# A macaron transformer layer with a mixture of experts: each expert's second weight matrix split into two parts once and kept in DRAM, the first matrix's parts in its own order, the expert rows transposed as fp32r

## The chip, the cores and the metric

The kernel runs on 1 core of one Trainium2 chip. The metric is the device time of one execution in microseconds (us). The kernel before took 1088.5 us (median of 3 runs, 1086.73 to 1088.76). The profile that is read here is of one execution that took 1086.71 us. Its span, from the first to the last instruction, is 1085.0 us.

## The reference

The input x has 8 sequences of 512 tokens of 128 numbers: 4096 tokens. Three steps follow each other:

```python
x = x + 0.5 * ffn(layernorm(x))
x = x + attention(layernorm(x))          # 16 heads of 8
x = x + 0.5 * ffn(layernorm(x))          # the same weights as the first
# ffn:
logits = xf @ Wg                         # 8 experts
top_vals, top_idx = top_k(logits, 2);  top_w = softmax(top_vals)
h = relu(einsum('td,edf->tef', xf, W1) + b1)          # W1: 8 x 128 x 512
sparse = einsum('te,tef,efd->td', combine, h, W2)     # W2: 8 x 512 x 128
out = sparse + combine @ b2 + relu(xf @ Ws1 + bs1) @ Ws2 + bs2
```

Everything is fp32.

## The kernel before, in words

**The two-part product.** TensorE multiplies the type fp32r in one pass. An fp32 operand is therefore written as a sum: `hi` is the value rounded to fp32r, and `lo` is the value minus `hi`. A product is three matmuls (`product`, lines 294 to 297): hi times hi on line 295, hi of the weights times lo of the data on line 296, lo of the weights times hi of the data on line 297.

**Stages.** (1) Up to about 117 us: the first feed-forward's router, with the shared experts of the 8 blocks of 512 tokens beside it. (2) 118 to 291 us: the first feed-forward's expert blocks. (3) 305 to 835 us: attention, with the router of the second feed-forward beside it. (4) Two shared blocks, then from 864 to 1031 us the expert blocks of the second feed-forward, then the other six shared blocks.

**Sorted rows.** The router gives every token two experts. GpSimd (POOL) writes each token's row with indirect DMAs into the DRAM tensor `xs`, sorted by expert (`pool_scatter`, line 766, 8 DMAs for each block of tokens). SyncE (SP) waits for all of them (line 842) before the first expert block is loaded. `NEX` is 23: each feed-forward has 23 expert blocks of 512 rows.

**One expert block k.** Blocks go through the engines as a pipeline; everything is in two buffers, by `par = k % 2`.
- SP (`load`, lines 808 to 822) reads the block's expert number and row address from SBUF, waits until DVE and POOL have read the buffers of block k-2, and issues three DMAs: W1 (256 KB) into `w1_raw`, the rows (260 KB) into `x_rows_sb`, W2 (256 KB) into `w2_raw`. All three count on one semaphore, `loaded`.
- TensorE (PE, `pe_blocks`) transposes the four 128x128 tiles of the rows of block k+1 after the second quarter of block k (`turn_x`, lines 299 to 304, plain fp32). For each of the four quarters c of the hidden layer it computes `hidden(k, c)` with W1's parts and `output(k-1, c)` with W2's parts: 24 matmuls of 512 columns in a block. After the third quarter it transposes the result of block k-2 (`turn_y`).
- ScalarE (ACT, `act_blocks`) takes bias and relu, writes h_hi, x_hi and the biased result yT.
- VectorE (DVE, `dve_blocks`) makes W1's parts: line 670 writes w1_hi and line 691 w1_lo. W1 lies in SBUF as d, then p, then c (hidden unit = 4p+c). The parts are stored as d, c, p, so each read steps over 16 bytes and each write is contiguous; PE then reads contiguous weights. DVE further makes w2_hi (line 697), x_lo, the four h_lo, the destination rows, and copies the result out of PSUM (line 718), after waiting that the buffer's four stores of block k-2 are done.
- POOL (`pool_blocks`) makes w2_lo (line 787), and then issues four indirect DMAs that store the result rows of block k-3 (line 796).

W1 and W2 are loaded and split again for each of the 46 expert blocks, although there are only 8 experts.

**The router beside the shared blocks.** `beside(k, place)` puts the router's steps for block k+2 between the four quarters of shared block k: DVE normalizes the next block at place 2 (line 607, it waits for POOL's rstd) and computes row numbers at place 3; POOL makes the rstd of block b+2 and then scatters block b. ACT does nothing of the router at places 1 to 3.

**After the expert blocks** SP waits for all stores (line 849) and issues the DMA `picked` (line 855), which begins the combination of results.

The SP queue also fills the attention's 4 MB stack `k_st` with zeros when the load of block 1 is issued (line 830).

Of the kernel before, what the change touches and what calls it, by code (L numbers as in the profile page):

```python
# [12 lines left out]

# [14 lines left out]
P = 128  # L28

# [25 lines left out]
def macaron(nc, x_in, Wq, bq, Wk, bk, Wv, bv, Wo, bo, Wg, W1, b1, W2, b2, Ws1, bs1, Ws2, bs2, out):  # L55
# [39 lines left out]
    with ctx:  # L95
        def sb(name, shape, dt=F32):
            return ctx.enter_context(nc.sbuf_tensor("sb_" + name, shape, dt))

# [7 lines left out]
        ident = sb("ident", [P, P])  # L106
# [79 lines left out]
        wg_in = sem("wg_in"); wg_parts = sem("wg_parts")  # L186
# [7 lines left out]
        for f in range(2):  # L194
# [4 lines left out]
            for kind, group in (("shared", sh), ("expert", ex)):  # L199
                s = sems(f"{kind}{f}", "h_ps relu h_hi h_lo h_used yT rows_ps rows")  # L200
                if kind == "expert":
                    s |= sems(f"{kind}{f}", "result w1_hi w1_lo w2_hi w2_lo x_ps x_hi x_lo")
                    s["loaded"] = sem2(f"loaded_{kind}{f}")
                    s["stored"] = sem2(f"stored_{kind}{f}")
                group.append(s)
        at = sems("att", "init biased stats mv var rstd xn nmax_parts s_ps s_read st_ps probs pv_ps ctx_raw rden "
# [4 lines left out]
        qk_out = sem("qk_out"); stack_const = sem("stack_const"); stack_zero = sem("stack_zero")  # L211
# [10 lines left out]
        H_BANK, O_BANK, T_BANK, Y_BANK = 0, 4, 6, 7  # L222

# [69 lines left out]
        def pe_blocks(pe, s, count, routed, beside=None, lo=0, after=None):  # L293
# [28 lines left out]
            def output(k, par, c):  # L322
# [21 lines left out]
            def body(k, par, half):  # L344
                for c in range(FC):
# [4 lines left out]
                    if exists(k - 1 - lo, count - lo):  # L350
                        output(k - 1, 1 - par, c)
# [231 lines left out]
        def dve_route(dve):  # L583
# [11 lines left out]
            def beside(k, place):  # L595
# [20 lines left out]
            dve.wait_ge(x_first, 16)  # L616
# [12 lines left out]
        def dve_shared_weights(dve):  # L629
# [5 lines left out]
            dve.wait_ge(dve_const, 8)  # L635
# [30 lines left out]
        def dve_blocks(dve, s, count, routed, beside=None, lo=0):  # L666
            def w1(k, par, half):
                dve.wait_ge(s["loaded"][par], 48 * (half + 1))
                wait(dve, s["h_ps"], FC * (k - 1))
                dve.tensor_copy(w1_hi[:, par, :, :], w1_raw[:, par, :].rearrange("d (p c) -> d c p", c=FC))\  # L670
                   .then_inc(s["w1_hi"], 1)

            def results(k, par, half):
# [15 lines left out]
            def w1_low(k, par):  # L689
                dve.wait_ge(s["w1_hi"], k + 1)  # L690
                dve.tensor_tensor(w1_lo[:, par, :, :], w1_raw[:, par, :].rearrange("d (p c) -> d c p", c=FC),
                                  w1_hi[:, par, :, :].bitcast(F32), ALU.subtract).then_inc(s["w1_lo"], 1)

            def w2(k, par, half):
                dve.wait_ge(s["loaded"][par], 48 * (half + 1))
                wait(dve, s["h_used"], FC * (k - 1))
                dve.tensor_copy(w2_hi[:, par, :, :].rearrange("p c d -> p (c d)"), w2_raw[:, par, :])\  # L697
                   .then_inc(s["w2_hi"], 1)
# [85 lines left out]
        def pool_blocks(pool, s, count):  # L784
            def w2(k, par):
                pool.wait_ge(s["w2_hi"], k + 1)
                pool.tensor_tensor(w2_lo[:, par, :, :].rearrange("p c d -> p (c d)"), w2_raw[:, par, :],  # L787
                                   w2_hi[:, par, :, :].rearrange("p c d -> p (c d)").bitcast(F32), ALU.subtract)\
                    .then_inc(s["w2_lo"], 1)

# [16 lines left out]
        def sp_blocks(sp, s, f, count):  # L807
            def load(k, par, half):
# [4 lines left out]
                wait(sp, s["w2_lo"], k - 1)  # L813
# [621 lines left out]
```

## Time and profile before

| what | value |
|---|---|
| median of 3 runs | 1088.5 us (1086.73 to 1088.76) |
| profiled execution | 1086.71 us, span 1085.0 us, mean granted TensorE clock 0.937 |
| PE busy | 943.5 us (87%) |
| DVE busy | 851.7 us (78%) |
| ACT busy | 696.3 us (64%) |
| POOL busy | 460.0 us (42%) |
| DMA | 109.54 MB, mean 101 GB/s |

A share of busy time is a mean over stages. PE is the matmul side, PEld the weight loads, which overlap with matmuls. A matmul's printed duration contains its pipeline; what it costs in a row of matmuls is the distance from one start to the next. In square brackets a timeline gives the idle time ahead of an instruction and what ended it; "issue" is time in which the profile shows nothing that was waited for. "<-" stands between what is written and what is read.

### The profile page before, as it was taken

Reading aid. Unit: us, or ns where it says so; the run is one execution under the profiler, and the core shown is the slowest. Engines: PE = TensorE matmul, PEld = TensorE weight load, DVE = VectorE, ACT = ScalarE, POOL = GpSimd, SP = SyncE. Lnnn points to the kernel's source line nnn. Section 1 sums busy time; section 2 is a strip of 40 time slices with the busy share of each in tenths; the row PEclk is TensorE's granted clock in tenths of the full one; section 3 lists DMA queues with packets and bytes.
Section 4 is the critical chain, followed back from the end, with each engine's and each line's share of the span. In section 5 each row is a group of like instructions: output and inputs, shape, how many; then the busy total and the mean of one; then the engine's idle time right before and its main releaser. Section 6 shows DMA issues by size and latency. Waiting matters only on the chain. (4 is left out here: it accounts for less than half of the span.)

```text
span 1085.0 us, 19281 instructions
## 1 busy us (share of the span) xinstructions
PE 943.5 (87%) x4864; PEld 618.3 (57%) x4864; DVE 851.7 (78%) x2149; ACT 696.3 (64%) x1232; POOL 460.0 (42%) x457
## 2 busy tenths in 40 slices
PE   3788589999617999999998899999996789999995
PEld 2567377777403445555554455555543567777774
DVE  6877469999528878888887888898963589999868
ACT  0457378888510676666665566766673478888784
POOL 4777238888721102011413204130304518888830
PEclk9999789999855999999999899999997789999998
DMA  7113644445214213130414014131100445454335
GB/s 181 48 48 129 229 127 155 155 155 156 75 61 137 78 35 114 36 112 21 133 36 125 28 35 132 33 100 36 56 3 21 144 121 156 155 155 155 101 102 157
DMA packets 88997, 109.54 MB, mean 101 GB/s; under 512 B 14616, under 2 KB 52632, under 8 KB 88920
## 3 DMA queue, kind: packets, MB, share of 16 engines
q1 hardware_dynamic: 78936, 88.09, 26.9%
q0 software_dynamic: 9984, 20.60, 5.7%
q8 instruction: 27, 0.44, 0.2%
q14 instruction: 50, 0.41, 0.1%
HBM read 62.41 MB, written 41.45 MB: 96 GB/s over the span
## 5 line engine op out<-in xcount | busy, mean ns | idle before, releaser
L1099 DVE TENSOR_REDUCE sb_nmax<-banks 128x1 f32<-128x512 f32 x512 | 331.4, 681 | 40.8 <-PE banks L938 33.4
L1037 ACT ACTIVATE sb_probs<-banks 128x512 f32<-128x512 f32 x320 | 179.3, 605 | 123.6 <-PE banks L947 119.0
L947 PE MATMUL banks<-sb_xb,sb_xT 128*128 128x512 f32 x512 | 228.5, 451 | 2.7 <-ACT sb_probs L1037 2.3
L938 PE MATMUL banks<-sb_xT,sb_xb 128*128 128x512 f32 x512 | 212.6, 423 | 18.3 <-DVE sb_nmax L1099 10.7
L796 POOL DMA_INDIRECT expert_rows<-sb_y_rows,sb_result_i x184 | 196.1, 1066 | 50.5 <-issue 49.6
L707 DVE TENSOR_TENSOR sb_h_lo<-banks,sb_h_hi 128x512 fp32r<-128x512 f32 x248 | 165.8, 687 | 44.6 <-ACT sb_h_hi L410 43.2
L947 PEld LDWEIGHTS banks<-sb_xb,sb_xT 128*128 128x128 f32 x512 | 96.0, 189 | 128.6 <-ACT sb_probs L1037 76.2
L410 ACT ACTIVATE sb_h_hi<-banks 128x512 fp32r<-128x512 f32 x248 | 148.8, 600 | 13.3 <-PE banks L297 1.3
L404 ACT ACTIVATE banks<-banks,sb_b_col 128x512 f32<-128x512 f32 x184 | 122.7, 667 | 26.4 <-PE banks L297 14.0
L938 PEld LDWEIGHTS banks<-sb_xT,sb_xb 128*128 128x128 f32 x512 | 99.4, 195 | 56.5 <-DVE sb_nmax L1099 36.5
L773 POOL DMA_INDIRECT sorted_rows<-sb_y_rows,sb_row_i x64 | 62.5, 976 | 93.8 <-DVE sb_row_i L542 76.5
L959 PE MATMUL banks<-sb_probs,sb_v_st 128*32 128x512 f32 x640 | 101.8, 604 | 0.2
L1037 ACT ACTIVATE sb_w_raw<-banks 128x512 f32<-128x512 f32 x128 | 73.1, 597 | 39.0 <-PE banks L947 35.1
L471 POOL TENSOR_SCALAR sb_vare<-sb_mv 128x4 f32<-128x4 f32 x24 | 5.6, 232 | 212.6 <-DVE sb_mv L464 212.5
L295 PE MATMUL banks<-sb_xb,sb_w_hi 128*128 128x512 f32 x184 | 85.9, 467 | 6.7 <-DVE sb_xb L702 4.2
L787 POOL TENSOR_TENSOR sb_w_lo<-sb_w_raw,sb_w_hi 128x512 fp32r<-128x512 f32 x46 | 59.9, 1303 | 62.6 <-DVE sb_w_hi L697 61.7
L773 POOL DMA_INDIRECT sorted_rows<-sb_xn,sb_row_i x64 | 63.1, 986 | 28.2 <-issue 17.9
L296 PE MATMUL banks<-sb_xb,sb_w_hi 128*128 128x512 f32 x184 | 74.0, 402 | 0.0
L297 PE MATMUL banks<-sb_xb,sb_w_lo 128*128 128x512 f32 x184 | 73.9, 402 | 0.0
L297 PE MATMUL banks<-sb_h_hi,sb_w_lo 128*128 128x512 f32 x184 | 72.7, 395 | 0.0
L295 PE MATMUL banks<-sb_h_hi,sb_w_hi 128*128 128x512 f32 x184 | 72.7, 395 | 0.0
L296 PE MATMUL banks<-sb_h_lo,sb_w_hi 128*128 128x512 f32 x184 | 72.0, 391 | 0.0
(177 smaller groups left out, 1723.5 us busy)
## 6 DMA issues: line engine op xcount, KB each, us to landing
sb_w_raw<-in_L_ffn_W_dram SPq DMA_DIRECT2D x92, 256.0 KB
sb_x_rows<-sorted_rows SPq DMA_DIRECT2D x46, 260.0 KB
sb_picked<-expert_rows SPq DMA_DIRECT2D x16, 512.0 KB, 4.6
sb_xb<-q_stacks SPq DMA_DIRECT2D x32, 192.0 KB
sb_xT<-k_stacks SPq DMA_DIRECT2D x128, 48.0 KB
sorted_rows<-sb_no_tokens SPq DMA_DIRECT2D x16, 260.0 KB, 2.7
sb_xT<-sb_probs SPq DMA_DIRECT2D x4, 1024.0 KB, 9.9
q_stacks<-sb_qk_hi SPq DMA_DIRECT2D x14, 256.0 KB
```

Source lines behind the costliest of these rows:

```text
L295: pe.matmul(o, wh, xh, start=first, stop=False)
L296: pe.matmul(o, wh, xl, start=False, stop=False)
L297: return pe.matmul(o, wl, xh, start=False, stop=last)
L404: act.activation(bank[:, H_BANK + c, :], bank[:, H_BANK + c, :], ACT.Relu, bias=bias)\
L410: act.activation(h_hi[:, c, :], bank[:, H_BANK + c, :], ACT.Copy).then_inc(s["h_hi"], 1)
L707: dve.tensor_tensor(h_lo[:, c, :], bank[:, H_BANK + c, :], h_hi[:, c, :].bitcast(F32), ALU.subtract)\
L773: pool.indirect_dma_start(xs, bass.IndirectOffsetOnAxis(ap=row_i[:, QT * b + t, j:j + 1], axis=0), rows[:, t, :], None).then_inc(s["scatte ...
L796: pool.indirect_dma_start(ys, bass.IndirectOffsetOnAxis(ap=result_i[:, par, j:j + 1], axis=0), y_rows[:, par, j, 0:D], None).then_inc(s["s ...
L938: pe.matmul(bank[:, S_BANK + third(par, j), :], q_st[:, g, qt * P:(qt + 1) * P], k_st[:, g, r, :], start=True, stop=True).then_inc(at["s_p ...
L947: pe.matmul(bank[:, ST_BANK + third(par, s), :], k_st[:, g, r, kt * P:(kt + 1) * P], q_st[:, g, :], start=True, stop=True).then_inc(at["st ...
L1037: act.activation(ring(s), bank[:, ST_BANK + third(par, s), :], ACT.Exp).then_inc(at["probs"], 1)
L1099: dve.tensor_reduce(nmax[:, g % 2, r:r + 1, qt], bank[:, S_BANK + third(par, j):S_BANK + third(par, j) + 1, :], AX.X, ALU.max, negate=True ...
```

## The change

- Once, beside the shared blocks 0 to 3 of the first feed-forward, W2 of two experts each is split: SP loads it (256 KB), ACT writes the high part, DVE the low part, SP stores both side by side (512 KB) in the DRAM tensor `w2_kept`. SP issues the load of expert e only when ACT has finished the high part of e-1.
- In an expert block W2's two parts come by one DMA of 512 KB, under a wait and a semaphore of their own, one step behind the block's other two DMAs. DVE's line 697 and POOL's line 787 are gone.
- W1's parts lie in W1's own order (d, p, c): DVE reads and writes contiguously, PE reads its weights with a step of 4 elements (16 bytes).
- `x_rows` and the identity matrix for `turn_x` are fp32r.
- Some semaphores are merged (`x_first` now counts x and Wg; constants of DVE and POOL; `stack_const`).

```diff
+    w2_kept = nc.dram_tensor("w2_parts", (E, P, 2 * F), F32, kind="Internal").ap()
-        w1_hi = sb("w1_hi", [P, 2, FC, P], F32R); w1_lo = sb("w1_lo", [P, 2, FC, P], F32R)
-        w2_hi = sb("w2_hi", [P, 2, FC, P], F32R); w2_lo = sb("w2_lo", [P, 2, FC, P], F32R)
-        x_rows_sb = sb("x_rows", [P, 2, SUB, W])
+        w1_hi = sb("w1_hi", [P, 2, P, FC], F32R); w1_lo = sb("w1_lo", [P, 2, P, FC], F32R)
+        w2_parts = sb("w2_parts", [P, 2, 2, FC, P], F32R)
+        x_rows_sb = sb("x_rows", [P, 2, SUB, W], F32R)
+        w2_whole = (w1_raw[:, 0], w2_raw[:, 0])
+        def w2_split_at(k):
+            return (2 * k, 2 * k + 1) if 0 <= 2 * k < E else ()
             def turn_x(k, par, half):
-                pe.wait_ge(s["loaded"][par], 48 * (half + 1))
+                pe.wait_ge(s["loaded"][par], 32 * (half + 1))
-                    mm = pe.transpose(bank[:, T_BANK, j * P:(j + 1) * P], x_rows_sb[:, par, j, 0:D], ident[:, :])
+                    mm = pe.transpose(bank[:, T_BANK, j * P:(j + 1) * P].bitcast(F32R), x_rows_sb[:, par, j, 0:D], ident_r[:, :])
-                    wh, wl, xh, xl = w1_hi[:, par, c, :], w1_lo[:, par, c, :], xb_hi[:, par, :], xb_lo[:, par, :]
+                    wh, wl, xh, xl = w1_hi[:, par, :, c], w1_lo[:, par, :, c], xb_hi[:, par, :], xb_lo[:, par, :]
-                    wh, wl = w2_hi[:, par, c, :], w2_lo[:, par, c, :]
+                    wh, wl = w2_parts[:, par, 0, c, :], w2_parts[:, par, 1, c, :]
                     if c == 0:
-                        pe.wait_ge(s["w2_lo"], k + 1)
+                        pe.wait_ge(s["w2_in"][par], 16 * (half + 1))
@@ act, beside the shared blocks
+                if place == 2:
+                    for e in w2_split_at(k):
+                        act.wait_ge(w2_whole_in, 16 * (e + 1))
+                        wait(act, w2_stored, 16 * (e - 1))
+                        act.activation(w2_parts[:, e % 2, 0, :, :].rearrange("p c d -> p (c d)"), w2_whole[e % 2], ACT.Copy)\
+                           .then_inc(w2_high, 1)
@@ dve, beside the shared blocks
                 elif place == 2 and b + 1 < NSH:
                     norm(b + 1)
+                    for e in w2_split_at(k):
+                        dve.wait_ge(w2_high, e + 1)
+                        dve.tensor_tensor(w2_parts[:, e % 2, 1, :, :].rearrange("p c d -> p (c d)"), w2_whole[e % 2],
+                                          w2_parts[:, e % 2, 0, :, :].rearrange("p c d -> p (c d)").bitcast(F32),
+                                          ALU.subtract).then_inc(w2_low, 1)
@@ dve_blocks
-                dve.tensor_copy(w1_hi[:, par, :, :], w1_raw[:, par, :].rearrange("d (p c) -> d c p", c=FC))\
+                dve.tensor_copy(w1_hi[:, par, :, :].rearrange("d p c -> d (p c)"), w1_raw[:, par, :])\
-                dve.tensor_tensor(w1_lo[:, par, :, :], w1_raw[:, par, :].rearrange("d (p c) -> d c p", c=FC),
-                                  w1_hi[:, par, :, :].bitcast(F32), ALU.subtract).then_inc(s["w1_lo"], 1)
-            def w2(k, par, half):
...
+                dve.tensor_tensor(w1_lo[:, par, :, :].rearrange("d p c -> d (p c)"), w1_raw[:, par, :],
+                                  w1_hi[:, par, :, :].rearrange("d p c -> d (p c)").bitcast(F32), ALU.subtract)\
@@ pool_blocks
-            def w2(k, par):
-                pool.wait_ge(s["w2_hi"], k + 1)
...
@@ sp_blocks
                 wait(sp, s["w1_lo"], k - 1)
-                wait(sp, s["w2_lo"], k - 1)
...
-                sp.dma_start(w2_raw[:, par, :], W2[bass.ds(e, 1), :, :].rearrange("o (p c) d -> (o p) (c d)", c=FC))\
-                  .then_inc(s["loaded"][par], 16)
+            def load_w2(k, par):
...
+                wait(sp, s["h_used"], FC * (k - 1))
...
+                sp.dma_start(w2_parts[:, par, :, :, :].rearrange("p h c d -> p (h c d)").bitcast(F32),
+                             w2_kept[bass.ds(e, 1), :, :].rearrange("o p f -> (o p) f")).then_inc(s["w2_in"][par], 16)
             def body(k, par, half):
-                load(k, par, half)
+                if exists(k, count):
+                    load(k, par, half)
+                if exists(k - 1, count):
+                    load_w2(k - 1, 1 - par)
@@ sync, after the padding rows
+            for e in range(E + 1):
+                if e < E:
+                    wait(sp, w2_low, e - 1)
+                    wait(sp, w2_high, e)
+                    sp.dma_start(w2_whole[e % 2], W2[e].rearrange("(p c) d -> p (c d)", c=FC)).then_inc(w2_whole_in, 16)
+                if e > 0:
+                    sp.wait_ge(w2_low, e)
+                    wait(sp, w2_stored, 16 * (e - 1))
+                    sp.dma_start(w2_kept[e - 1], w2_parts[:, (e - 1) % 2, :, :, :].rearrange("p h c d -> p (h c d)").bitcast(F32))\
+                      .then_inc(w2_stored, 16)
```

## Rows read from the trace of the kernel before

**Rows 1.** Busy time by engine in two stretches: two looped blocks, and block 3 to 4

```profile
core 0: us, PE busy (x) PEld busy (x) DVE busy (x) ACT busy (x) POOL busy (x), PEclk, DMA share, GB/s
187.30:200.72 13.42, 13.39 (x65) 10.15 (x63) 12.89 (x24) 11.59 (x21) 11.22 (x11) 1.00 0.49 157
147.46:153.86 6.40, 6.40 (x33) 5.29 (x32) 6.04 (x13) 5.63 (x11) 0.61 (x2) 1.00 0.41 126
```

**Rows 2.** Timeline of POOL, one looped block (start us, us, instruction)

```profile
187.55 1.32 POOL L787 TENSOR_TENSOR sb_w_lo<-sb_w_raw,sb_w_hi 128x512 fp32r<-128x512 f32 x1
...
194.34 1.30 POOL L787 TENSOR_TENSOR sb_w_lo<-sb_w_raw,sb_w_hi 128x512 fp32r<-128x512 f32 x1
```

**Rows 3.** Waits of SP's queue (in total us, times, longest)

```profile
SPq L219 <- POOL sb_w_lo L787: 63.5, 21, 3.3
```

**Rows 4.** Timeline of PE: expert-row transposes of both feed-forwards, and matmuls behind one

```profile
160.34 0.60 PE L303 MATMUL banks<-sb_ident,sb_x_rows 128*128 128x128 f32 x4
160.69 0.47 PE L295 MATMUL banks<-sb_xb,sb_w_hi 128*128 128x512 f32 x1
161.01 0.39 PE L296 MATMUL banks<-sb_xb,sb_w_hi 128*128 128x512 f32 x1
161.23 0.39 PE L297 MATMUL banks<-sb_xb,sb_w_lo 128*128 128x512 f32 x1
...
274.90 0.60 PE L303 MATMUL banks<-sb_ident,sb_x_rows 128*128 128x128 f32 x4
...
893.68 0.60 PE L303 MATMUL banks<-sb_ident,sb_x_rows 128*128 128x128 f32 x4
...
1015.01 0.63 PE L303 MATMUL banks<-sb_ident,sb_x_rows 128*128 128x128 f32 x4
```

**Rows 5.** Groups by line and shape (busy us, mean ns, idle before): DVE's weight splits

```profile
L691 DVE TENSOR_TENSOR sb_w_lo<-sb_w_raw,sb_w_hi 128x512 fp32r<-128x512 f32 x46 | 48.9, 1063 | 0.1
L670 DVE CAST sb_w_hi<-sb_w_raw 128x512 fp32r<-128x512 f32 x46 | 47.1, 1024 | 11.9 <-DMA sb_w_raw<-in_L_ffn_W_dram 11.8
L697 DVE CAST sb_w_hi<-sb_w_raw 128x512 fp32r<-128x512 f32 x46 | 19.3, 420 | 0.0
L638 DVE TENSOR_TENSOR sb_ws_lo<-sb_w_raw,sb_ws_hi 128x512 fp32r<-128x512 f32 x1 | 0.7, 678 | 0.0
```

**Rows 6.** Timeline of PE: two router matmuls of 8 columns on 128x128 fp32r weights

```profile
45.67 0.25 PE L237 MATMUL banks<-sb_wg_lo,sb_xT 128*128 128x8 f32 x1
45.78 0.25 PE L238 MATMUL banks<-sb_wg_hi,sb_xT 128*128 128x8 f32 x1
```

**Rows 7.** The page's costliest groups: ACT's 128x512 copy

```profile
L410 ACT ACTIVATE sb_h_hi<-banks 128x512 fp32r<-128x512 f32 x248 | 148.8, 600 | 13.3 <-PE banks L297 1.3
```

**Rows 8.** DMA issues (KB each, median us to landing): a lone load of 256 KB

```profile
sb_X<-in_L_attn_x_dram SPq DMA_DIRECT2D x1, 256.0 KB, 2.9
```

**Rows 9.** Timeline of DVE in the router stage and at its end: idle in brackets

```profile
61.09 1.34 DVE L479 TENSOR_SCALAR sb_xn<-sb_X,sb_mv,sb_rstd 128x128 f32<-128x128 f32 x4 [2.15 <-POOL sb_rstd L473]
...
72.68 1.34 DVE L479 TENSOR_SCALAR sb_xn<-sb_X,sb_mv,sb_rstd 128x128 f32<-128x128 f32 x4 [2.46 <-POOL sb_rstd L473]
...
84.27 1.34 DVE L479 TENSOR_SCALAR sb_xn<-sb_X,sb_mv,sb_rstd 128x128 f32<-128x128 f32 x4 [1.55 <-POOL sb_rstd L473]
...
122.44 0.62 DVE L670 CAST sb_w_hi<-sb_w_raw 128x512 fp32r<-128x512 f32 x1 [7.64 <-DMA sb_w_raw<-in_L_ffn_W_dram]
```

**Rows 10.** End of the first expert stage: timelines of PE, POOL and SP

```profile
290.57 1.09 PE L341 MATMUL banks<-sb_ident,sb_yT 128*128 128x128 f32 x4 [2.02 <-DVE sb_y_rows L718]
...
302.47 0.95 POOL L796 DMA_INDIRECT expert_rows<-sb_y_rows,sb_result_i  x1 [0.30 <-issue]
...
304.72 0.94 SPq L855 DMA_DIRECT2D sb_picked<-expert_rows  x2
```

**Rows 11.** The chain that ended last, at the end of the second expert stage

```profile
1031.67 3.25 issue
1035.09 0.59 DVE sb_y_rows L718
```

More of the change, by code:

```diff
@@ L14 @@
+import math
 from contextlib import ExitStack
@@ L28 @@
 P = 128
+FIRST_BYTE = 16512
 def wait(eng, sem, value):
@@ L95, in macaron, with sb_over @@
     with ctx:
+        at_byte, sizes = {}, [FIRST_BYTE]
         def sb(name, shape, dt=F32):
+            at_byte[name] = sum(sizes)
+            size = (2 if dt == BF16 else 4) * math.prod(shape[1:])
+            sizes.append((size + 31) // 32 * 32)
             return ctx.enter_context(nc.sbuf_tensor("sb_" + name, shape, dt))
+        def sb_over(name, shape, dt, over):
+            return nc.alloc_sbuf_tensor_at("sb_" + name, shape, dt, offset=at_byte[over])
         def sem(name):
@@ L155, in macaron @@
         yT = sb("yT", [P, 2, BLK]); y_rows = sb("y_rows", [P, 2, SUB, W])
-        xa = x_rows_sb
+        xa = sb_over("xa", [P, 2, SUB, W], F32, "x_rows")
         xr = y_rows
-        xrT_hi, xrT_lo = (w1_hi[:, p, :, :].rearrange("p c n -> p (c n)") for p in range(2))
+        xrT_hi, xrT_lo = (w1_hi[:, p, :, :].rearrange("p n c -> p (n c)") for p in range(2))
         picked = sb("picked", [P, 2, QT, 2, D])
@@ L201, in macaron @@
                 if kind == "expert":
-                    s |= sems(f"{kind}{f}", "result w1_hi w1_lo w2_hi w2_lo x_ps x_hi x_lo")
-                    s["loaded"] = sem2(f"loaded_{kind}{f}")
+                    s |= sems(f"{kind}{f}", "result w1_hi w1_lo x_ps x_hi x_lo")
+                    s["loaded"] = sem2(f"loaded_{kind}{f}"); s["w2_in"] = sem2(f"w2_in_{kind}{f}")
                     s["stored"] = sem2(f"stored_{kind}{f}")
                 group.append(s)
-        at = sems("att", "init biased stats mv var rstd xn nmax_parts s_ps s_read st_ps probs pv_ps ctx_raw rden "
+        at = sems("att", "biased stats mv var rstd xn nmax_parts s_ps s_read st_ps probs pv_ps ctx_raw rden "
                          "nmaxT_ps nmaxT turn_ps turned ctxT_ps ctxT o_ps added v_ps v xT_ps xT q_ps q k_ps k "
@@ L320, in hidden, with output @@
                 product(bank[:, H_BANK + c, :], wh, wl, xh, xl, True, True).then_inc(s["h_ps"], 1)
-            def output(k, par, c):
+            def output(k, par, half, c):
                 if routed:
-                    wh, wl = w2_hi[:, par, c, :], w2_lo[:, par, c, :]
+                    wh, wl = w2_parts[:, par, 0, c, :], w2_parts[:, par, 1, c, :]
                     if c == 0:
-                        pe.wait_ge(s["w2_lo"], k + 1)
+                        pe.wait_ge(s["w2_in"][par], 16 * (half + 1))
                 else:
@@ L350, in body @@
                     if exists(k - 1 - lo, count - lo):
-                        output(k - 1, 1 - par, c)
+                        output(k - 1, 1 - par, half - 1 + par, c)
                     if c == 1 and routed and exists(k + 1, count):
@@ L614, in beside @@
                     dve_gates(dve, s)
-            dve.wait_ge(x_first, 16)
+            dve.wait_ge(x_first, 32)
             stats(0)
@@ L667, in w1 @@
             def w1(k, par, half):
-                dve.wait_ge(s["loaded"][par], 48 * (half + 1))
+                dve.wait_ge(s["loaded"][par], 32 * (half + 1))
                 wait(dve, s["h_ps"], FC * (k - 1))
-                dve.tensor_copy(w1_hi[:, par, :, :], w1_raw[:, par, :].rearrange("d (p c) -> d c p", c=FC))\
+                dve.tensor_copy(w1_hi[:, par, :, :].rearrange("d p c -> d (p c)"), w1_raw[:, par, :])\
                    .then_inc(s["w1_hi"], 1)
@@ L690, in w1_low @@
                 dve.wait_ge(s["w1_hi"], k + 1)
-                dve.tensor_tensor(w1_lo[:, par, :, :], w1_raw[:, par, :].rearrange("d (p c) -> d c p", c=FC),
-                                  w1_hi[:, par, :, :].bitcast(F32), ALU.subtract).then_inc(s["w1_lo"], 1)
-            def w2(k, par, half):
[L695 to L698, printed above, removed]
+                dve.tensor_tensor(w1_lo[:, par, :, :].rearrange("d p c -> d (p c)"), w1_raw[:, par, :],
+                                  w1_hi[:, par, :, :].rearrange("d p c -> d (p c)").bitcast(F32), ALU.subtract)\
+                   .then_inc(s["w1_lo"], 1)
             def x_lo(k, par):
@@ L818, in load @@
                   .then_inc(s["loaded"][par], 16)
-                sp.dma_start(x_rows_sb[:, par, :, :], xs[rows_k, :].rearrange("(s p) d -> p s d", p=P))\
+                sp.dma_start(x_rows_sb[:, par, :, :].bitcast(F32), xs[rows_k, :].rearrange("(s p) d -> p s d", p=P))\
                   .then_inc(s["loaded"][par], 16)
-                sp.dma_start(w2_raw[:, par, :], W2[bass.ds(e, 1), :, :].rearrange("o (p c) d -> (o p) (c d)", c=FC))\
-                  .then_inc(s["loaded"][par], 16)
+            def load_w2(k, par):
+                at_k = slice(k, k + 1) if isinstance(k, int) else bass.ds(k, 1)
+                e = sp.value_load(blk_e[0:1, at_k], min_val=0, max_val=E - 1)
+                wait(sp, s["h_used"], FC * (k - 1))
+                alone(sp)
+                sp.dma_start(w2_parts[:, par, :, :, :].rearrange("p h c d -> p (h c d)").bitcast(F32),
+                             w2_kept[bass.ds(e, 1), :, :].rearrange("o p f -> (o p) f")).then_inc(s["w2_in"][par], 16)
             def body(k, par, half):
-                load(k, par, half)
+                if exists(k, count):
+                    load(k, par, half)
+                if exists(k - 1, count):
+                    load_w2(k - 1, 1 - par)
                 if s is ex[0] and isinstance(k, int) and k == 1:
@@ L842, in sp_blocks @@
                 sp.wait_ge(rt[f]["scattered"][p], 16 * 2 * NT // 2)
-            steps(sp, 0, count, 2, 2 + (count - 2) // 2 * 2, body)
+            sp.wait_ge(w2_stored, 16 * E)
+            steps(sp, 0, count + 1, 2, 2 + (count - 2) // 2 * 2, body)
         def sp_pick(sp, f, b, par):
@@ L1348, in _ @@
                                base=0, pattern=[[1, P]], channel_multiplier=-1).then_inc(pool_const, 1)
[L1349 to L1351 removed]
+            pool.memset(v_st[:, :, :, :, :], 0.0).then_inc(pool_const, 1)
+            pool.wait_ge(pool_const, POOL_CONSTS + 1)
+            pool.memset(v_st[:, :, :, :, HD], 1.0).then_inc(pool_const, 1)
             pool_route(pool)
@@ L1410 @@
 POOL_CONSTS = 11
-DVE_CONSTS = 10
+DVE_CONSTS = 11
 _INS = ["L0_attn_x", "L0_attn_Wq", "L0_attn_bq", "L0_attn_Wk", "L0_attn_bk", "L0_attn_Wv", "L0_attn_bv",
```

42 lines of the change are left out of this document (17 added, 25 removed).

## The prediction

> **What bounds the kernel now.** I read the busy time in stretches first, then each engine's timeline, then the waits. In two looped expert blocks of 13.42 us PE is busy for 13.39, DVE for 12.89, ACT for 11.59 and POOL for 11.22 [rows 1]. By these shares PE is the bound. The period says otherwise. The transposes of the rows of block 5 start at 160.34 and those of block 22 at 274.90, so a block takes (274.90 − 160.34)/17 = 6.74 us; in the second feed-forward it is (1015.01 − 893.68)/18 = 6.74 [rows 4]. The same work of PE took 6.40 us a little earlier, when POOL had only 0.61 us to do [rows 1]. So PE can do a block in 6.40. What sits at 6.74? On POOL the split on line 787 begins at 187.55 and again at 194.34, 6.8 us later, and what lies between is the four stores, which follow without a wait [rows 2]. SP's queue shows the link: it waits for POOL's line 787 for 63.5 us in the first feed-forward, up to 3.3 at a time [rows 3]. The circle is: POOL's split, SP's load of the block after next, PE's transposes of it. POOL needs 1.30 (the split) + about 5.44 (four stores) = 6.74. "PE busy" hides the wait, because a matmul that is stretched by it counts as busy.
>
> **W2 kept in two parts.** In a block this removes line 697 from DVE (0.42 [rows 5]) and line 787 from POOL (1.30 to 1.32 [rows 2]). POOL falls to 5.44 a block. The next bound is PE with 6.40; ACT has 11.59/2 = 5.8 and DVE 12.89/2 = 6.45, less what follows [rows 1].
>
> **W1's parts in W1's order, on DVE.** Line 691 falls from 1.063 to the 0.678 of the same operation read contiguously (line 638), line 670 from a mean of 1.024 to line 697's 0.420 [rows 5]. With line 697 gone DVE saves 0.385 + 0.604 + 0.42 = 1.4 us a block and comes to about 5.0, off the path.
>
> **W1's parts, on PE.** The weights are now read at a step of 16 bytes; no row of before has such a load, so I bound it. Contiguous: two router matmuls of 8 columns start 0.11 us apart [rows 6], and since 8 columns are nothing, that is one load of 128 columns. Lower end for the new one: also 0.11, if the step is free. DVE shows what the step costs another reader: the cast took 0.62 with it, when POOL did not disturb [rows 9], against 0.420 without [rows 5], 0.39 ns an element; the subtraction 1.063 against 0.678, 0.75 ns an element [rows 5]. Times 128 that is 0.05 or 0.10. The upper end from these rows is therefore 0.21; higher ones are a rival below. A matmul of 512 columns takes 161.23 − 161.01 = 0.22 to 0.23 [rows 4] and loads run beside the matmul before. So I take 0.21, nearest to a subtraction of this very tensor, and it is hidden in all but two places a block: the first matmul behind `turn_x` and behind `turn_y`. There the load is exposed already: 160.69 to 161.01 is 0.32, 0.10 above the norm [rows 4]. Cost +0.10 × 2 = +0.20 a block.
>
> The Trainium skill speaks against this step ("SBUF — State Buffer", the box on SBUF cachelines): lines of 16 bytes need at least two hits each, and every access here goes to a new one. DVE's rows agree in sign, and whether the weight loader pays more than DVE is the slower rival below.
>
> **The transposes as fp32r.** The four take 160.69 − 160.34 = 0.35 us, 0.0875 each, now [rows 4]. Bounds: at worst each is paced by its weight load, 0.11 instead of 0.0875, +0.09 a block (+4 over 46); at best they shrink to nothing, −0.35 (−16). The nearest row is the present one, I take 0.
>
> **Period and the two loops.** New period 6.40 + 0.20 = 6.60, against POOL's 5.44 and DVE's 5.0. That is −0.14 × 17 = −2.4 in the first and −0.14 × 18 = −2.5 in the second loop.
>
> **The new transfers.** A block moves 256 KB more: (157 × 13.42 + 524)/13.2 = about 200 GB/s where the engines showed a share of 0.49 at 157 GB/s [rows 1], thus about 0.62. On SP the W2 load of block k−1 stands behind load k, and waits for the hidden parts of block k−2, which ACT and PE have read by then; behind it load k+1 is queued. A lone 256 KB took 2.9 us from issue to landing [rows 8], 512 KB perhaps 4, in a period of 6.6, and now load k+1 no longer waits for POOL, which frees up to 3.3 [rows 3]. I cost it at nothing; without that cover each late block would cost PE what the transfer is late, 1 us × 46 at most. The 4 MB of zeros (line 830) go through the same queue once, as before; W2 behind them and no longer in front changes the start by under 1 us either way.
>
> **The split beside the shared blocks.** Four times two experts. ACT adds 2 × 0.60 [rows 7]. But the load of expert e is issued only after the high part of e−1, so the second of a pair makes ACT wait for a whole lone load: 2.9 [rows 8] + about 0.3 of hand-over. Together 4.4 us in which ACT delivers no h; some 0.4 of it was idle, so I take 4.0 × 4 = 16 us inserted. DVE's low parts (0.678 each [rows 5]) fall into the same time, as it waits for ACT. What absorbs it: DVE waits for POOL's rstd in three blocks, 2.15 + 2.46 + 1.55 = 6.2, and 7.64 for the first expert load, which is timed by POOL's scatters and not by the shared blocks [rows 9]. Cover 13.8, net +2.2. Bounds: 0, if the scatter chain alone sets the start, to +7, if only the last idle covers half of what comes in the last blocks. The stores of `w2_kept` (512 KB) and the merged semaphores wait for things long done: 0.
>
> **The ends of the stages.** The first stage's end is POOL's backlog: PE's last `turn_y` stands at 290.57, but POOL's last store is at 302.47 and the DMA `picked` at 304.72 [rows 10]. With POOL's 5.44 against 6.6 no backlog is left: rows of block 22 ready at about 291.3 + 5.4 of stores + 1.0 of landing gives 297.7, −7.0. In the second stage DVE's last copy waits 3.25 for a store to free its buffer [rows 11]; this goes, and 0.4 of what follows: −3.7.
>
> **Sum.** +2.2 − 2.4 − 7.0 − 2.5 − 3.7 = −13.4. Against the profiled execution's own 1086.7 (1085.0 span and 1.7 around it) that is 1073.3; this execution lies 1.8 below the median of 1088.5, so 1075.0 against the median. Own range 1069 to 1080: the load's step at half its price and the splits at 0 (−3.5 − 2.2), or the splits at +7 (+4.8).
>
> **Rivals.** *Slower: the weight load doesn't fit under a matmul.* Twelve loads a block read W1's parts, 12 × 46 = 552. As soon as one takes over 0.229 us, PE pays the difference 552 times, and the gain of 13.5 us is gone from 0.229 + 13.5/552 = 0.253 us on. With four times the contiguous load, if every element fetched a whole 16-byte line at the pace of four, 0.44 us: (0.44 − 0.229) × 552 = +116, 1191. With three times, 0.33: +56, 1131. For it: the step costs DVE 50 to 60% [rows 5, 9]. Against it: by the same share the load would be 0.17, well under. Chance 0.18.
>
> *The step is free* to the loader: period 6.40, another −0.20 × 35 = −7, 1068; with cheaper transposes down to 1064. For it: 0.11 per load is 0.86 ns an element, slow enough to hide a line change. Chance 0.17.
>
> *The splits cost more than is covered.* If ACT's stalls also delay PE's transposes for the router, POOL's scatters come late by the same amount and the cover of 7.64 [rows 9] disappears: 16 − 6.2 = +10 instead of +2.2, 1083; more if PE, idle for 4 us four times, is granted the lower clock for a while (the mean is 0.937 now). Chance 0.12, up to 1088.
>
> *POOL isn't the bound*, and the period of 6.74 is PE's with loop overheads: only the ends gain, 1080. Against it: the 6.40 of [rows 1] and the waits of SP [rows 3]. It lies in the forecast's range and shares its chance of 0.53 with it.
>
> **How the numbers follow.** Forecast 0.53, slower rival 0.18, free step 0.17, dear splits 0.12. A measurement of this kernel can tell some 0.2%, 2.2 us, from no change. Faster: 0.53 + 0.17 + 0.07 of the splits' case; the rest of that, 0.05, is the same; slower 0.18. The range runs from 1064 (cheap transposes with a free step) to 1092 (dear splits and a load slightly above 0.229), which leaves out most of the slower rival.
>
> **What would show it.** Right: in two looped blocks starts of `turn_x` 6.60 apart and POOL with idle time; SP without a wait on POOL; first matmuls behind the transposes 0.40 apart; line 670 at 0.42, line 691 at 0.68; `picked` at about 7 us behind PE's last `turn_y`; DVE's idle before its first expert cast near 0 to 4 instead of 7.64; ACT waiting about 2.9 for a DMA at four places. Wrong: matmuls of `hidden` over 0.24 apart while those of `output` stay at 0.23 (the slower rival); a new wait of PE for `w2_parts` or of DVE for `w1_raw` in the loop (transfers not hidden); a start of block 0 over 5 us later.

## The result, and the profile after

The change makes the kernel slower by half a percent: 1091.35 us median (1087.65 to 1097.45, 20 runs) against 1086.83 for the kernel before, a ratio of 1.0048 (95% interval 1.0036 to 1.0059). One of the 20 executions of the kernel before was slow (1355.59 us); the median includes it, the ratios compare fast executions alone. Repeated beside other kernels the ratio was 1.0033 (1.0019 to 1.0047). The forecast was 1075.0, faster. The profiled execution after has a span of 1086.1 us, 1.1 above that of before; the rest of the 4.5 us between the medians is not in this profile; the end of the part on the prediction says what is known of it.

Busy time by engine, in the stretch of the looped blocks that was shown of before [rows 1]:

```profile
core 0: us, PE busy (x) PEld busy (x) DVE busy (x) ACT busy (x) POOL busy (x), PEclk, DMA share, GB/s
187.30:200.72 13.42, 13.42 (x66) 11.96 (x65) 10.35 (x23) 11.82 (x21) 7.88 (x9) 1.00 0.68 203
```

POOL is relieved as forecast (11.22 to 7.88) and DVE too (12.89 to 10.35). PE is busy without a gap, and PEld, the weight loads, rose from 10.15 to 11.96 for nearly the same number of loads. That column is where part of the loops' gain went.

PE's timeline after, transposes of the expert rows (line 323) of blocks 0, 1, 2, 3, 5, 8, 9 and 22, and of blocks 4 and 22 in the second feed-forward, with matmuls behind those of block 8 [rows 4]:

```profile
124.97 0.50 PE L323 MATMUL banks<-sb_ident_r,sb_x_rows 128*128 128x128 f32 x4
130.59 0.67 PE L323 MATMUL banks<-sb_ident_r,sb_x_rows 128*128 128x128 f32 x4
143.63 0.75 PE L323 MATMUL banks<-sb_ident_r,sb_x_rows 128*128 128x128 f32 x4 [6.95 <-DMA sb_x_rows<-sorted_rows]
...
152.25 0.46 PE L323 MATMUL banks<-sb_ident_r,sb_x_rows 128*128 128x128 f32 x4
...
165.59 0.46 PE L323 MATMUL banks<-sb_ident_r,sb_x_rows 128*128 128x128 f32 x4
...
185.61 0.46 PE L323 MATMUL banks<-sb_ident_r,sb_x_rows 128*128 128x128 f32 x4
185.91 0.60 PE L315 MATMUL banks<-sb_xb,sb_w_hi 128*128 128x512 f32 x1
186.34 0.40 PE L316 MATMUL banks<-sb_xb,sb_w_hi 128*128 128x512 f32 x1
186.58 0.40 PE L317 MATMUL banks<-sb_xb,sb_w_lo 128*128 128x512 f32 x1
186.82 0.40 PE L315 MATMUL banks<-sb_h_hi,sb_w_parts 128*128 128x512 f32 x1
...
188.32 0.40 PE L316 MATMUL banks<-sb_xb,sb_w_hi 128*128 128x512 f32 x1
...
192.30 0.46 PE L323 MATMUL banks<-sb_ident_r,sb_x_rows 128*128 128x128 f32 x4
...
279.08 0.46 PE L323 MATMUL banks<-sb_ident_r,sb_x_rows 128*128 128x128 f32 x4
...
895.51 0.46 PE L323 MATMUL banks<-sb_ident_r,sb_x_rows 128*128 128x128 f32 x4
...
1015.68 0.46 PE L323 MATMUL banks<-sb_ident_r,sb_x_rows 128*128 128x128 f32 x4
```

The period is (279.08 − 165.59)/17 = 6.676 in the first loop and (1015.68 − 895.51)/18 = 6.676 in the second, where it was 6.74. The four transposes take 0.30 (185.61 to 185.91) instead of 0.35. The first matmul behind them now takes 186.34 − 185.91 = 0.43 instead of 0.32. All the other matmuls stand a little further apart too, those on W2's parts included. From 188.32 to the transposes of block 9 at 192.30 there are 17 in a row, (192.30 − 188.32)/17 = 0.234. Before, there were 15 in a row between these two lines, (147.46 − 144.02)/15 = 0.229:

```profile
144.02 0.39 PE L295 MATMUL banks<-sb_h_hi,sb_w_hi 128*128 128x512 f32 x1
...
147.46 0.60 PE L303 MATMUL banks<-sb_ident,sb_x_rows 128*128 128x128 f32 x4
```

The weight loads by line (count, busy us, mean ns), on W1's parts first and on W2's last:

```profile
L316 PEld LDWEIGHTS banks<-sb_xb,sb_w_hi 128*128 128x128 f32 x184 | 59.1, 321 | 0.5
L317 PEld LDWEIGHTS banks<-sb_xb,sb_w_lo 128*128 128x128 f32 x184 | 57.2, 311 | 0.7
L315 PEld LDWEIGHTS banks<-sb_h_hi,sb_w_parts 128*128 128x128 f32 x184 | 35.1, 191 | 0.5
```

A load at a step of 16 bytes prints 0.31 to 0.32 us, a contiguous one 0.19. The printed figure contains a latency (contiguous loads can follow each other every 0.11 [rows 6]), but the difference of 0.12 is real: where a load is exposed, the matmul behind it comes 0.11 later. My estimate for the pace of such a load is 0.11 + 0.12 = 0.23, just the time of the matmul that should hide it; no run has such loads in a row.

SP's timeline, and the chain that ended last, around the rows of block 2. Line 854 is the zeros:

```profile
125.74 4.74 SPq L854 DMA_DIRECT2D sb_xT<-sb_probs  x4
133.68 0.35 SPq L832 DMA_DIRECT2D sb_w_raw<-in_L_ffn_W_dram  x1
134.23 1.07 SPq L834 DMA_DIRECT2D sb_x_rows<-sorted_rows  x1
```

```profile
134.23 9.36 DMA sb_x_rows<-sorted_rows
```

The same place before: PE's wait for block 2, and the stretch from block 2's transposes to block 3's, before and then after.

```profile
139.69 1.12 PE L303 MATMUL banks<-sb_ident,sb_x_rows 128*128 128x128 f32 x4 [5.41 <-DMA sb_w_raw<-in_L_ffn_W_dram]
```

```profile
139.69:147.46 7.77, 7.77 (x29) 6.37 (x29) 4.74 (x8) 5.36 (x9) 0.70 (x1) 0.76 0.06 21
```

```profile
143.63:152.25 8.62, 8.62 (x28) 7.13 (x29) 3.81 (x7) 5.45 (x10) 0.00 (x0) 0.66 0.26 79
```

The end of the first expert stage after, on DVE (the copies of the result rows of blocks 20 and 21), POOL (the first and the last of the last twelve stores) and SP [rows 10]:

```profile
290.74 0.68 DVE L744 COPY sb_y_rows<-banks 128x512 f32<-128x512 f32 x1
292.35 0.68 DVE L744 COPY sb_y_rows<-banks 128x512 f32<-128x512 f32 x1
```

```profile
292.23 0.96 POOL L814 DMA_INDIRECT expert_rows<-sb_y_rows,sb_result_i  x1 [1.42 <-DVE sb_y_rows L744]
...
306.11 0.96 POOL L814 DMA_INDIRECT expert_rows<-sb_y_rows,sb_result_i  x1 [0.30 <-issue]
```

```profile
308.36 0.94 SPq L880 DMA_DIRECT2D sb_picked<-expert_rows  x2
```

Before, block 20's copy and POOL's first store of these rows were:

```profile
286.40 0.68 DVE L718 COPY sb_y_rows<-banks 128x512 f32<-128x512 f32 x1
```

```profile
288.59 0.96 POOL L796 DMA_INDIRECT expert_rows<-sb_y_rows,sb_result_i  x1 [0.31 <-issue]
```

After, POOL idles for 1.42 us and then issues twelve stores without a gap. Counted from block 22's transposes, the copy starts at 11.5 before and 11.7 after, the first of the twelve stores at 13.7 and 13.15. So only about 0.5 us of this end was a backlog of POOL; the rest is three blocks' stores behind one late copy.

At the end of the second stage DVE's last copy waits for a store to free its buffer. It waited 3.25 [rows 11], and now:

```profile
1031.04 3.89 issue
1035.10 0.59 DVE sb_y_rows L744
```

Where the 1.1 us of the two profiles come from, by differences of the same rows in both: first transposes 124.97 against 122.48, +2.5; from there to block 5, 40.6 against 37.9, +2.8; the first loop −1.1; from block 22's transposes to `picked` 29.3 against 29.8, −0.5; `picked` to the second stage's first transposes, which the change doesn't touch, −2.0 (in the profiles of the 14 kernels of this case the stretch takes 560.5 to 564.1, so the −2.0 lies within the scatter); the second stage to block 22 −0.9, of which its loop −1.2; the rest +0.4.

### The profile page after: what moved, and what is told of

Read it like the earlier page. It is cut to its first block, busy times and chain, and to the rows that moved or that the text cites. A ratio compares the mean times of both kernels' runs of the same rounds, so it can differ in the third digit from the quotient of the medians.

```text
span 1086.1 us, 19483 instructions
## 1 busy us (share of the span) xinstructions
PE 947.9 (87%) x4864; PEld 656.3 (60%) x4864; DVE 804.9 (74%) x2112; ACT 699.5 (64%) x1240; POOL 382.7 (35%) x411
## 4 chain that ended last, share of the span: by engine, by line
PE 71%; DVE 8%; issue 6%; DMA 5%; POOL 4%; ACT 3%; SPq 2%; DVEq 0%; ACTq 0%; POOLq 0%
PE banks L972 12%; PE banks L984 10%; PE banks L963 10%; PE banks L315 10%; PE banks L317 9%; PE banks L316 9%; POOL sorted_rows L797 2%; DVE sb_nmax L1124 2%; PE banks L361 2%; PE banks L1032 1%; POOL expert_rows L814 1%; DVE sb_X L784 1%; PE banks L1011 1%; PE banks L323 1%; PE banks L250 1%
## 5 line engine op out<-in xcount | busy, mean ns | idle before, releaser
L814 POOL DMA_INDIRECT expert_rows<-sb_y_rows,sb_result_i x184 | 178.4, 969 | 188.2 <-DVE sb_y_rows L744 143.9
L315 PE MATMUL banks<-sb_xb,sb_w_hi 128*128 128x512 f32 x184 | 92.7, 504 | 6.0 <-DVE sb_xb L728 5.8
L316 PE MATMUL banks<-sb_xb,sb_w_hi 128*128 128x512 f32 x184 | 75.3, 409 | 0.0
L315 PE MATMUL banks<-sb_h_hi,sb_w_parts 128*128 128x512 f32 x184 | 73.5, 400 | 0.0
L317 PE MATMUL banks<-sb_h_hi,sb_w_parts 128*128 128x512 f32 x184 | 73.5, 399 | 0.0
L316 PE MATMUL banks<-sb_h_lo,sb_w_parts 128*128 128x512 f32 x184 | 72.9, 396 | 0.0
L984 PE MATMUL banks<-sb_w_raw,sb_v_st 128*32 128x512 f32 x256 | 68.2, 612 | 0.0
```

Source lines behind the costliest of these rows:

```text
L315: pe.matmul(o, wh, xh, start=first, stop=False)
L316: pe.matmul(o, wh, xl, start=False, stop=False)
L317: return pe.matmul(o, wl, xh, start=False, stop=last)
L814: pool.indirect_dma_start(ys, bass.IndirectOffsetOnAxis(ap=result_i[:, par, j:j + 1], axis=0), y_rows[:, par, j, 0:D], None).then_inc(s["s ...
L984: mm = pe.matmul(heads(bank, r, RP)[:, CTX_BANK, :], v_st[:, par, kt, g * R + r, :], ring(R * q + r), start=kt == 0, stop=kt == QT - 1)
```

## The experiments

Where it isn't said otherwise, "below the changed kernel" is against its median of 1091.35 us.

**1. W1's parts contiguous again.** The changed kernel with

```diff
-w1_hi = sb("w1_hi", [P, 2, P, FC], F32R)
-wh, wl = w1_hi[:, par, :, c], w1_lo[:, par, :, c]
+w1_hi = sb("w1_hi", [P, 2, FC, P], F32R)
+wh, wl = w1_hi[:, par, c, :], w1_lo[:, par, c, :]
```

and DVE reading W1 at a step, as before.

> Only W1's parts are put back in the order d, c, p (DVE reads at a step, PE reads weights contiguously). Theory 'weights': the step costs PE 0.43 - 0.32 = 0.11 us at two places a block and about 0.006 us in each of the twelve matmuls that stand on W1's parts, 0.29 in all, so the loop's period falls from 6.675 to 6.39-6.45 us and the time by 35 x 0.25 = 9 us against the changed kernel. Rival 'transfers': the W2 transfer queued one step behind and the denser DMA traffic set 6.675; then the period stays within 0.05 and so does the time within 2 us. Rival 'DVE': with 1.0 us a block back on DVE (9.9 of 13.0 busy now) DVE becomes the bound; period 6.5 to 6.7 and DVE without idle time.

1081.91 us, ratio 0.995 (0.9932 to 0.9968): 9.4 below the changed kernel, as the theory of the weights said, although the period is not quite there: transposes at 165.01 (block 5) and 275.62 (block 22) give 6.507, above the 6.39 to 6.45 of that theory. The rest is the third theory in small. Timelines of PE and DVE in this run:

```profile
194.26 0.40 PE L317 MATMUL banks<-sb_h_hi,sb_w_parts 128*128 128x512 f32 x1
194.77 0.49 PE L315 MATMUL banks<-sb_xb,sb_w_hi 128*128 128x512 f32 x1
```

```profile
193.57 1.06 DVE L722 TENSOR_TENSOR sb_w_lo<-sb_w_raw,sb_w_hi 128x512 fp32r<-128x512 f32 x1
```

PE wants the next block's low part at 194.26 + 0.23 = 194.49 and DVE has it at 193.57 + 1.06 = 194.63. With the load of the weights behind it PE starts at 194.77: 0.3 us lost in every other block. Where DVE isn't late, in the first blocks, a block takes 6.33 on PE:

```profile
152.36 0.46 PE L323 MATMUL banks<-sb_ident_r,sb_x_rows 128*128 128x128 f32 x4
158.69 0.46 PE L323 MATMUL banks<-sb_ident_r,sb_x_rows 128*128 128x128 f32 x4
165.01 0.46 PE L323 MATMUL banks<-sb_ident_r,sb_x_rows 128*128 128x128 f32 x4
```

So the step of 16 bytes costs PE 6.676 − 6.33 = 0.34 us a block.

**2. Plain fp32 transposes.** The changed kernel with `x_rows_sb` and the identity matrix as fp32 in `turn_x`.

> Only the transposes of expert rows are put back to plain fp32. They took 0.35 us before and 0.30 after (four). If that is their whole effect: period 6.675 + 0.05 = 6.725, time +2 us. If they cost or give nothing in place: within 0.5 us of the changed kernel.

1091.21 us, 1.0048 (1.0028 to 1.0069); period 6.73 (168.29 to 282.71). The 0.05 us a block is there in the period; the 2 us that were expected of it don't show between the medians (0.1 apart). The fp32r transposes are worth 0.05 a block and no more.

**3. Strided weights in the kernel before.**

> The kernel before with W1's parts in W1's own order and nothing else. Theory 'weights': POOL (6.74 a block) still bounds the loop, PE needs 6.40 + 0.29 = 6.69 and hides behind it, so the period stays 6.74 to 6.76 and the time within 2 us of before. DVE loses about 1 us of work a block to no effect. Rival: DVE was part of the bound (12.89 of 13.42 busy); then the period falls below 6.7.

1087.16 us, 1.0 (0.9986 to 1.0014), period 6.75 (160.31 to 275.06). PE's floor with the step (6.73, experiment 2) and POOL's 6.74 are equal, so the layout costs nothing there. DVE, 12.40 us busy in 13 before (187 to 200), had 10.63 here and nothing came of it. But since PE alone needs 6.73, this run can't tell whether DVE was part of the bound before.

**4. W2 kept in two parts, and nothing else.**

> W2 kept in two parts alone: W1's parts contiguous and the transposes plain fp32, as before. Theory 'weights': period 6.40 to 6.50, so 35 x 0.28 = 10 us below before in the loops, less 5 us for the later start (the splits beside the shared blocks and the queue behind the zeros): about 5 us faster than before. Rival 'transfers': no faster than the changed kernel.

1082.35 us, 0.9958 (0.9943 to 0.9973), 4.5 below before, period (277.43 − 166.47)/17 = 6.53, a little above the expected 6.50. From block 3 to block 5 a block takes 6.40 here and 6.73 in experiment 2. The two kernels differ in W1's layout alone, which so costs 0.33. W2's part of the change alone is a gain, W1's layout takes it back. The rival of the transfers falls with it: the 512 KB transfers are all here.

**5. The zeros late.** `k == 1` becomes `k == count - 1` in SP's `body`.

> The changed kernel with the 4 MB of zeros issued at the last expert block of the first stage instead of at block 1; the work is the same. Theory 'queue': in the changed kernel the rows of block 2 take 9.36 us to land behind the zeros, and blocks 1 to 3 start 13.04 and 8.62 us apart instead of 6.7. Without them the three intervals become 6.0 to 7 us and the time falls by 7 to 9 us. Rival: the zeros then collide with the last W2 transfers and the stores, the start of the combination moves back by as much: within 2 us.

1085.21 us, 0.998 (0.9964 to 0.9997), 6 below the changed kernel, a little under the 7 to 9 expected. PE's transposes of blocks 0 to 3:

```profile
126.12 0.51 PE L323 MATMUL banks<-sb_ident_r,sb_x_rows 128*128 128x128 f32 x4 [0.20 <-DMA sb_x_rows<-sorted_rows]
131.74 0.67 PE L323 MATMUL banks<-sb_ident_r,sb_x_rows 128*128 128x128 f32 x4
137.67 0.45 PE L323 MATMUL banks<-sb_ident_r,sb_x_rows 128*128 128x128 f32 x4
143.78 0.46 PE L323 MATMUL banks<-sb_ident_r,sb_x_rows 128*128 128x128 f32 x4
```

The intervals are 5.6, 5.9 and 6.1, and block 22's transposes come 8.5 us earlier (270.61). But `picked` is issued at 304.07, only 4.3 earlier: both theories hold, one at each end. The zeros stand ahead of block 22's W2 on SP's queue, which takes 12.23 us to land, and PE waits 6.37 for it. From the chain that ended last:

```profile
274.91 12.23 DMA sb_w_parts<-w_parts
```

**6. The loads of W2 in pairs.** ACT waits for both of a pair, and SP issues both as soon as the pair before is split.

```diff
-act.wait_ge(w2_whole_in, 16 * (e + 1))
+act.wait_ge(w2_whole_in, 32 * (e // 2 + 1))
-wait(sp, w2_low, e - 1); wait(sp, w2_high, e)
+wait(sp, w2_low, e // 2 * 2)
```

> The changed kernel with both experts' loads of a pair issued together, one shared block ahead, so that ACT waits for no DMA between the two. Theory 'stall': ACT's four waits of 2.9 to 3.0 us go, POOL's last scatter comes 2 to 3 us earlier (117.6 now, 114.6 before), and so does the first expert block: 2 to 3 us faster. Rival: the start is held by POOL's chain for another reason and the time stays within 1 us.

1086.4 us, 0.9996 (0.9984 to 1.0007). The first transposes come at 123.00, 2.0 us earlier, and POOL's last scatter starts at 115.51 instead of 117.58, so the stall did set the start. (In the kernel before it starts at 113.68; the 114.6 of the expectation is its end.) Only 1.1 of it is left at block 5 (164.49), because block 2 then waits longer behind the zeros, and the span is only 0.8 shorter (1085.3). The median is 4.9 below the changed kernel, more than the 2 to 3 expected; the profile doesn't show where.

**7. The result rows earlier.** DVE's `rows(k - 2)` stands before the fourth `h_low` instead of behind it.

> The changed kernel with DVE's copy of the result rows of block k-2 before the fourth h_lo of block k instead of behind it. Theory 'drain': the end of an expert stage is the last three blocks' twelve stores, 12 x 1.263 = 15.2 us on POOL, which follow the copy of block 20's rows, and that stands behind the last h_lo in DVE's order. The copy comes 1.5 to 2.3 us earlier, so the stage ends as much earlier, twice: 3 to 4 us in all. Rival 'POOL backlog', on which the prediction rested: POOL has no idle time ahead of these stores, so nothing moves (under 0.5 us).

1084.84 us, 0.9986 (0.9976 to 0.9996). With block 22's transposes in place (279.10) DVE copies block 20's rows at 289.03 instead of 290.74, and `picked` is issued at 306.66 instead of 308.36: 1.7 for 1.7. The span is 3.5 shorter (1082.6), as the drain theory says for two stages, and the median 6.5, more than it says. The backlog theory falls.

**8. Experiments 1, 5, 6 and 7 together,** with DVE's cast of W1 moved ahead of the first `h_low`.

> W1's parts contiguous, the zeros late, the W2 loads in pairs, the rows earlier, and DVE's cast of W1 ahead of the block's first h_lo, so that line 722 no longer ends after PE wants it (0.3 us in every other block of the run with contiguous parts). If the parts add up: 9 + 8 + 2.5 + 3.5 and 0.13 x 35 = 4.5, 27 us below the changed kernel, 1063 to 1066. If they hide each other (zeros against the start, rows against the drain): 1070 to 1075.

1069.14 us, 0.9841 (0.9827 to 0.9854), between the two expectations and in neither. The period is 6.44, and the collision at the end (experiment 5) is still in it.

**9. The changed kernel again.**

> The changed kernel itself once more, as the reference for the runs beside it. 1088 to 1095 us, 0.2 to 0.7% slower than before, if its median of 1091.35 holds on this occasion too.

1089.9 us, 1.0033 (1.0019 to 1.0047); transposes of blocks 5 and 22 at 165.72 and 279.21, the same profile as the first.

**10. The zeros behind the last W2 transfer** (`k == count`), otherwise as 8.

> As the version with all parts, with the zeros issued one step later still, behind the last W2 transfer. Theory 'collision': in the run with the zeros at the last block they stood ahead of block 22's W2 on SP's queue and held its pipeline back, 4.2 of the 8.5 us that the start had won. Behind it they only meet the stores: 3 to 4 us below the version with all parts, about 1065.5. Rival: the stores suffer as much, within 1 us.

1064.42 us, 0.9794 (0.978 to 0.9807), 4.7 below experiment 8: the collision. `picked` follows block 22's transposes by 29.2 us again, where it was 34.9 in experiment 8.

**11. A step of 8 bytes.** The one edit to the changed kernel is the layout: `w1_hi` becomes `[P, 2, 2, P, 2]`, DVE reads W1 as "d (p a c) -> d a p c" with two neighbours c, PE reads `w1_hi[:, par, c // 2, :, c % 2]`.

> The changed kernel with W1's parts stored in two halves, so that PE's weights stand 8 bytes apart instead of 16 and DVE reads two neighbours at a time. If what costs PE is that every weight lies in a 16-byte line of its own (the Trainium skill, SBUF - State Buffer, the box on SBUF cachelines), two weights a line load at the contiguous pace: printed loads 0.19 instead of 0.31 us, period 6.35 to 6.5. If any step costs in proportion, the loads print about 0.25 and the period is 6.50 to 6.60. If only contiguity counts, 0.31 and 6.675.

1078.09 us, 0.9922 (0.9907 to 0.9936), 11.8 below the changed kernel of the same occasion (experiment 9). Weight loads, and DVE's two operations, by line:

```profile
L316 PEld LDWEIGHTS banks<-sb_xb,sb_w_hi 128*128 128x128 f32 x184 | 37.0, 201 | 3.3
L317 PEld LDWEIGHTS banks<-sb_xb,sb_w_lo 128*128 128x128 f32 x184 | 36.6, 199 | 7.2
L315 PEld LDWEIGHTS banks<-sb_h_hi,sb_w_parts 128*128 128x128 f32 x184 | 34.8, 189 | 7.0
L722 DVE TENSOR_TENSOR sb_w_lo<-sb_w_raw,sb_w_hi 128x512 fp32r<-128x512 f32 x46 | 31.4, 682 | 0.1
L701 DVE CAST sb_w_hi<-sb_w_raw 128x512 fp32r<-128x512 f32 x46 | 20.0, 435 | 5.8 <-DMA sb_x_rows<-sorted_rows 5.7
```

The load is nearly as fast as a contiguous one (0.20 against 0.19), DVE pays nothing for reading two neighbours at a time (0.68 and 0.43, as contiguously), and the period is (273.87 − 164.87)/17 = 6.41. That is 0.08 above the 6.33 of contiguous weights with the same transposes (experiment 1), where 16 bytes cost 0.34. (PE's 6.40 of [rows 1] contains the slower fp32 transposes.) So neither the cost in proportion to the step nor contiguity as such survives, but the pairs aren't quite free to PE. The Trainium skill ("SBUF — State Buffer", the box on SBUF cachelines) says that a 16-byte line needs at least two accesses for full bandwidth. DVE's 0.68 and 1.06 agree with it; on PE most of the cost goes (0.34 to 0.08), not all.

**12. Experiment 10 with this layout.**

> As c1, with the 8-byte halves in place of contiguous parts. DVE gets back part of the 1.0 us a block that the 16-byte reads cost. If the load is free at 8 bytes and DVE's tardiness was the last wait in the loop: period 6.35 in both loops, 35 x 0.07 = 2 us below c1. If the load isn't free at 8 bytes: as much above c1 as the period says (0.1 us = 3.5 us).

1061.63 us, 0.9777 (0.9761 to 0.9792): 2.8 below experiment 10, 25 below before. The period is 6.40, not the 6.35 that was expected of a free load. Against experiment 10's 6.44 and 6.43 that makes about 1.1 us in the two loops; where the rest of the 2.8 comes from stays open.

## Why the prediction went wrong

**The bound: right, but it hid a coincidence.** POOL held the loop at 6.74: from 160 to 275 us it waited for nothing that the profile shows. PE can do 6.40. Every run that relieves POOL relieves DVE too, so DVE's share in the 6.74 isn't measured by itself. The prediction's price for the layout put PE at 6.60. It is 6.676.

**"It is hidden in all but two places a block": the step that failed in the loops.** The layout was to cost 0.20 a block and costs 0.33 (experiments 2 and 4). The two exposed loads were sized well: 0.43 against the 0.42 that follows from [rows 4], 0.22 a block in all. The remaining 0.11 or so is in the 22 other matmuls, which stand 0.234 apart instead of 0.229, although their loads were to be hidden. The prediction took the load as 0.21, from DVE's price of the step, and put nothing there; by my estimate it paces at 0.23, with no room under a matmul. The transposes, taken as 0, gave 0.05 back: 6.40 + 0.33 − 0.05 = 6.68. In the sum −4.9 became −2.2. The slower rival named a load too long for its matmul, but it charged only the twelve matmuls on W1's parts with the excess over 0.229, which makes (0.23 − 0.229) × 552 = 0.6 us, where some 35 × 0.11 = 3.9 were lost. Why the matmuls on W2's parts moved apart as well isn't shown.

**"No backlog is left": the term that failed most.** The ends of the stages were to bring −7.0 and −3.7; they brought −0.5 and +0.4 (the latter with the last six shared blocks in it). [Rows 10] show POOL without a gap and I read all of it as backlog. Only 0.5 was. The rest is order: DVE copies block 20's rows behind its last `h_lo`, the twelve stores of three blocks (12 × 1.263 = 15.2 us) follow, and DVE's copy of block 22 must wait until block 20's stores have freed the buffer. For the same reason the wait of [rows 11] didn't go, as the prediction had it, but went from 3.25 to 3.89. The rows that would have told are DVE's last three copies of result rows, all behind the stage's last `h_lo`. Experiment 7 shows it.

**"Under 1 us either way": the zeros.** From block 0 to block 5 the changed kernel loses 2.8 us. The load of block 2 was already late behind the 4 MB: PE idled 5.41 us for it before, and 6.95 now. Some 1.2 of the 2.8 are between the transposes of blocks 1 and 2, this wait. Another 0.9 are behind it: block 2 to 3 takes 8.62 instead of 7.77, at a granted clock of 0.66 instead of 0.76 (a mixture of the two levels, 1.2 and 2.4 GHz), after the longer idle time. The rest is the layout and the start. Experiment 5 shows the place to be worth 8.5 us at the start; part of that the kernel before had to pay as well.

**The splits: right in size, by another path.** +2.2 was forecast for the first transposes and +2.5 came, ACT's four waits lasted 2.9 to 3.0 us, and experiment 6 takes 2.0 back. But POOL's scatters were to stay where they were, and they didn't. Last scatter before, last scatter after, and what POOL and ACT waited for after:

```profile
113.68 0.96 POOL L773 DMA_INDIRECT sorted_rows<-sb_xn,sb_row_i  x1 [0.30 <-issue]
```

```profile
117.58 0.96 POOL L797 DMA_INDIRECT sorted_rows<-sb_xn,sb_row_i  x1 [0.30 <-issue]
```

```profile
POOL sorted_rows L797 <- DVE sb_row_i L568: 4.7, 3, 2.2
ACT sb_w_parts L395 <- DMA sb_w_raw<-in_L_ffn_W_dram: 11.9, 4, 3.0
```

The last scatter starts 3.9 us later, because DVE's row numbers come late, which POOL never waited for before. This is what the rival of the dear splits described, in small. That the start moved by 2.5 only is partly luck: in the eight profiles with this split the first transposes start between 124.97 and 127.78.

**DVE, POOL, transposes.** Lines 701 and 722 print 0.43 and 0.68 as forecast; POOL has idle time; the transposes gave 0.05 a block where 0 was taken.

The sum by its terms: +2.5 +2.8 −1.1 −0.5 −2.0 −0.9 +0.4 is +1.1 on the spans (before rounding), against −13.4. What stays open is the rest of the difference of medians: executions of the changed kernel lie 10 us apart, and its profiled one is among the shortest. The layout isn't the cause alone: experiments 6 and 7 have it too and scatter by 5.1 and 3.5 us, and experiment 4 hasn't and scatters by 6.5. In experiments 6 and 7 the medians fell by 4.9 and 6.5 where the spans of the profiles fell by 0.8 and 3.5. No run tells more.

## What to carry to other kernels

Before an access pattern is moved from one engine to another, price it on the engine that receives it, against the instruction that has to hide it; here a step of 16 bytes was free for nobody, and storing pairs (8 bytes) was free for DVE and nearly so for PE. A run without a gap at the end of a stage is no proof of a backlog: look when the first of its inputs was made, and what stands ahead of that in its maker's order. And where two engines' floors lie within 1%, as POOL's 6.74 and PE's 6.73 in experiment 3 do, relieving one shows nothing until the other moves too.

## What the runs showed of the hardware

A weight load of 128 fp32r columns prints 0.19 us contiguously, 0.20 at 8 bytes and 0.31 at 16 bytes. With twelve of 24 matmuls of a block on such weights the block takes 6.33, 6.41 and 6.68 us. DVE's subtraction over 512 elements takes 0.68 contiguously or two neighbours at a time, and 1.06 at 16 bytes. With the zeros in flight, 260 KB took 9.36 us to land, where the median of such loads is 3.2, and 512 KB took 12.23, where it is 3.6. After PE had idled 6.95 us the granted clock was 0.66 over the next block, after 5.41 us 0.76.
